# A bias matmul over 128 partitions in place of 3, in a graph network with residual and layer norm

## The chip, the cores and the metric

One core of a Trainium2 chip runs the kernel. The metric is the device time of one execution in microseconds (us); the kernel before takes 808.49 us, the median of 3 runs (808.38 to 808.59).

## What is computed

There are 100,000 nodes with 128 features each (`x`) and 25,000 edges (`src`, `dst`), sorted by `dst`. Cut to what matters, the reference is:

```python
edge_input = concatenate([x[src], x[dst]], axis=-1)
h = relu(edge_input @ msg_w1 + msg_b1)
message = h @ msg_w2 + msg_b2
messages = segment_sum(message, dst, num_segments=N)
u = relu(concatenate([x, messages], axis=-1) @ upd_w1 + upd_b1)
y = x + u @ upd_w2 + upd_b2
out = (y - mean(y)) / sqrt(var(y) + 1e-5)
```

The output bias `upd_b2` is the one that this change is about. Nodes without an edge have messages of zero, so every node is first computed without messages, and the rows of nodes that have edges are written over afterwards.

## The kernel before

The nodes are cut into 49 groups of 2048 rows (the first is shifted so that all have the same size), the edges into 49 groups of 512. Group g holds 16 node rows and 4 edge rows in each partition. The first five groups are written out, the others run in a loop of four groups. Buffers of what is loaded are rings of four groups (`RING`), so a buffer is used again four groups later. Every engine runs its own list in order, and semaphores with counts tie them.

In each group, and on each engine:

- SyncE (SP) waits for the buffer of `node_x` to be free and loads 1 MB of it (`load_x`, L231), loads the indices `src_i` and `dst_i` (`load_ends`, L244 and L248) and a row of marks (`load_same`, L254), then stores the group of four before (`store`, L268). That store waits until ScalarE and VectorE have normalised that group (`act_normed`, `dve_normed`).
- GpSimd (POOL) issues twelve indirect DMAs: four gathers of `src_x` (L809, no bounds check), four of `dst_x` (L814, with one), and four scatters (L820) that write the edge rows of the group five before to `out`. A scatter waits, through `nodes_stored`, for the store of the node rows of the next group to have landed.
- TensorE (PE) turns 512 rows at a time with four transposes (L360), multiplies them by weights that are split in a high and a low part (`product`, three matmuls of 512 columns: L366, L367, L369), and makes the output rows with `rows_out` (L404, four f32 matmuls of 128x128, each of which is two instructions). Four node quarters (0 to 3) and the edge rows give five such outputs a group. `message` is L426.
- Ahead of each `rows_out` a matmul puts the bias into the bank (`bias_out`, L390, bf16, 512 columns): the stationary tile is `ones`, the moving one is `b_parts`, whose three rows are the bias as a sum of three bf16 values, and the four products are added to it. It runs 245 times (49 groups of 5). For the edge rows it stands ahead of `node_pre` of quarter 0, for the others just ahead of their L404.
- ScalarE (ACT) copies the turned rows out (L492), applies the relus (L499 for nodes, L505 for the edge rows, L528 for the messages' hidden layer), adds the bias to the message (L536) and normalises most rows (L518).
- VectorE (DVE) computes the low part of each turned copy (`low_part`, L602, which frees the turned bank), adds `x` to the outputs (`residual`, L617), takes statistics (L622), normalises some rows (L642), and once a group sums the messages along the edges with a scan (`sum_edges`, L666) and adds them to the pre-activation (`edge_update`, L675).

The order on DVE within group g is: low part 0, residual 3 of the group before, low part 1, its edge residual, low part 2, residual 0, low parts src and dst, residual 1, a run of L642, low part 3, residual 2, a run of L642, the scan, `edge_update`. The edge residual writes `edge_z`, a ring of four, so it first waits for the scatter of the group four before:

```python
if what == "edge":
    if not isinstance(g, int) or g >= RING:
        dve.wait_ge(scattered[q], 16 * QUAD * (use(i, r) - 1))
```

At the start, the three rows of `b_parts` are written by three small DMAs of SP (L305) from `b_split`, which lies in one partition.

Of the kernel before, what the change touches and what calls it, by code (L numbers as in the profile page):

```python
# [10 lines left out]
BF16 = mybir.dt.bfloat16  # L11
I32 = mybir.dt.int32

P = 128
QUAD = 4
W = QUAD * P
# [27 lines left out]
def gnn_resnorm(nc, x, src, dst, msg_w1, msg_b1, msg_w2, msg_b2, upd_w1, upd_b1, upd_w2, upd_b2, out):  # L44
# [25 lines left out]
    with ExitStack() as ctx:  # L70
        def sb(name, shape, dt=F32):
            return ctx.enter_context(nc.sbuf_tensor(name, shape, dt))

        def sem(name):
            return ctx.enter_context(nc.semaphore(name))

        def sems(name):
# [18 lines left out]
        b_h, b_msg2, b_fold, b_u, eps = (sb(n, [P, 1]) for n in ("b_h", "b_msg2", "b_fold", "b_u", "eps"))  # L96
        b_row = sb("b_row", [1, 3, P])
        b_split = sb("b_split", [1, 3, QUAD, P], BF16)
        b_parts = sb("b_parts", [3, W], BF16)
        ones = sb("ones", [3, P], BF16)  # L100
        zeros_i = sb("zeros_i", [1, P], I32)
        ends_i = sb("ends_i", [1, 2 * P], I32)

# [49 lines left out]
        checks_in = sem("checks_in")  # L153
        waits_passed = sem("waits_passed")
        ident_made, pads_made, edges_ready = (sem(n) for n in ("ident_made", "pads_made", "edges_ready"))
        consts_made, split_made, rest_made, parts_in = (
            sem(n) for n in ("consts_made", "split_made", "rest_made", "parts_in"))
        set_pe, set_act = sem("set_pe"), sem("set_act")
        x_in, z_stored = sems("x_in"), sems("z_stored")
        src_i_in, dst_i_in, same_in = sems("src_i_in"), sems("dst_i_in"), sems("same_in")  # L160
# [53 lines left out]
        def whole(a):  # L214

            return a.rearrange("(p c) -> p c", p=P)
# [8 lines left out]
        def _(sp):  # L225
# [75 lines left out]
            load_bias(b_h, msg_b1, message_weights_in)  # L301
            sp.dma_start(all_before[:, :], whole(dst_pad[0:E_PAD])).then_inc(before_in, 16)
            sp.wait_ge(split_made, 3)
            for k in range(3):
                sp.dma_start(b_parts[k:k + 1, :], b_split[:, k, :, :].rearrange("a q f -> a (q f)")).then_inc(parts_in, 16)  # L305
            load_ends(0, 1)
# [496 lines left out]
        def _(pool):  # L803
# [78 lines left out]
                pool.wait_ge(rewritten, done + 64)  # L882

            pool.memset(zeros_i[:, :], 0).then_inc(pads_made, 1)
            pool.memset(ends_i[:, 0:P], -1).then_inc(pads_made, 1)
            pool.memset(ends_i[:, P:], N).then_inc(pads_made, 1)
            pool.memset(ident[:, :], 0.0).then_inc(ident_made, 1)
# [67 lines left out]
```

## Time and profile before

| | |
|---|---|
| median of 3 runs | 808.49 us |
| the profiled execution | 808.8 us, of which the span is 807.3 |
| PE busy | 762.1 us (94%) |
| DVE busy | 710.5 us (88%) |
| ACT busy | 678.2 us (84%) |
| POOL busy | 581.4 us (72%) |
| DMA queues, share of 16 engines | 38.9% and 15.7% |

A timeline row reads: start in us from the span's start, duration in us, engine, line of the kernel, operation, output tile <- input tiles, shape, and how many instructions of a kind the row merges; in brackets the idle time of the engine just before it and what ended it. "issue" means that the profile shows nothing that the engine waited for. PE is the matmul itself, PEld the load of its stationary tile. Matmuls overlap, since a duration reaches from the first column's entry to the last one's exit: the distance from start to start tells what one costs in a row of them.

### The profile page before, as it was taken

Reading aid. Unit: us, or ns where it says so; the run is one execution under the profiler, and the core shown is the slowest. Engines: PE = TensorE matmul, PEld = TensorE weight load, DVE = VectorE, ACT = ScalarE, POOL = GpSimd, SP = SyncE. Lnnn points to the kernel's source line nnn. Section 1 sums busy time; section 2 is a strip of 40 time slices with the busy share of each in tenths; the row PEclk is TensorE's granted clock in tenths of the full one; section 3 lists DMA queues with packets and bytes.
Section 4 is the critical chain, followed back from the end, with each engine's and each line's share of the span. In section 5 each row is a group of like instructions: output and inputs, shape, how many; then the busy total and the mean of one; then the engine's idle time right before and its main releaser. Section 6 shows DMA issues by size and latency. Waiting matters only on the chain. (4 is left out here: it accounts for less than half of the span.)

```text
span 807.3 us, 18075 instructions
## 1 busy us (share of the span) xinstructions
PE 762.1 (94%) x4515; PEld 571.2 (71%) x4515; DVE 710.5 (88%) x1607; ACT 678.2 (84%) x1417; POOL 581.4 (72%) x599
## 2 busy tenths in 40 slices
PE   3999999999999999999999999999999999999940
PEld 2777777777777777777777777777777777777720
DVE  3889989999998998998999899999899999989970
ACT  2688988989898898898898989889889898998960
POOL 4775777777777777777777777777777777777334
PEclk9999999999999999999999999999999999999985
DMA  5656456556546645645654664664565565464140
GB/s 178 182 145 211 161 192 226 174 166 228 195 160 211 218 160 200 224 165 179 229 183 157 225 208 157 206 226 157 194 225 171 168 230 192 160 210 158 75 174 27
DMA packets 56235, 147.47 MB, mean 183 GB/s; under 512 B 26764, under 2 KB 34070, under 8 KB 43803
## 3 DMA queue, kind: packets, MB, share of 16 engines
q1 hardware_dynamic: 37401, 110.30, 38.9%
q0 software_dynamic: 18816, 36.97, 15.7%
q8 instruction: 7, 0.11, 0.1%
q14 instruction: 11, 0.09, 0.0%
HBM read 84.71 MB, written 64.30 MB: 185 GB/s over the span
## 5 line engine op out<-in xcount | busy, mean ns | idle before, releaser
L518 ACT ACTIVATE node_z<-node_z,shift,scale 128x128 f32<-128x128 f32 x723 | 297.1, 483 | 0.8 <-DVE shift L635 0.8
L820 POOL DMA_INDIRECT out<-edge_z,out_i x196 | 194.7, 993 | 81.4 <-issue 74.4
L809 POOL DMA_INDIRECT src_x<-in_x,src_i x196 | 188.3, 961 | 74.7 <-issue 58.9
L814 POOL DMA_INDIRECT dst_x<-in_x,dst_i x196 | 197.2, 1006 | 59.8 <-issue 58.5
L404 PE MATMUL out_ps<-w_out,node_u 128*128 128x128 f32 x1568 | 227.0, 288 | 0.0
L404 PEld LDWEIGHTS out_ps<-w_out,node_u 128*128 128x128 f32 x1568 | 189.7, 191 | 44.5 <-issue 44.2
L602 DVE TENSOR_TENSOR node_xT<-turned_ps,node_xT 128x512 fp32r<-128x512 f32 x196 | 134.3, 685 | 53.8 <-ACT node_xT L492 50.4
L622 DVE BATCH_NORM_STATS2 stats<-node_z 128x6 f32<-128x256 f32 x392 | 150.2, 425 | 0.1
L499 ACT ACTIVATE node_u<-pre_ps,b_u 128x512 f32<-128x512 f32 x196 | 133.2, 680 | 9.7 <-PE pre_ps L369 2.7
L617 DVE TENSOR_TENSOR node_z<-out_ps,node_x 128x512 f32<-128x512 f32 x196 | 133.7, 682 | 6.9 <-PE out_ps L404 2.1
L360 PE MATMUL turned_ps<-ident,node_x 128*128 128x128 f32 x784 | 118.6, 274 | 7.0 <-DMA node_x<-in_x 7.0
L492 ACT ACTIVATE node_xT<-turned_ps 128x512 fp32r<-128x512 f32 x196 | 116.4, 594 | 8.4 <-PE turned_ps L360 8.4
L360 PEld LDWEIGHTS turned_ps<-ident,node_x 128*128 128x128 f32 x784 | 97.3, 142 | 24.1 <-issue 7.3
L366 PE MATMUL pre_ps<-node_xT,upd_parts 128*128 128x512 f32 x196 | 110.7, 565 | 0.0
L390 PE MATMUL out_ps<-b_parts,ones 3*128 3x512 bf16 x245 | 94.3, 385 | 0.0
L369 PE MATMUL pre_ps<-node_xT,upd_parts 128*128 128x512 f32 x196 | 81.4, 415 | 0.0
L528 ACT ACTIVATE edge_h<-edge_ps,b_h 128x512 f32<-128x512 f32 x49 | 57.7, 1177 | 27.4 <-PE edge_ps L369 27.4
L367 PE MATMUL pre_ps<-node_xT,upd_parts 128*128 128x512 f32 x196 | 78.0, 398 | 0.0
L505 ACT ACTIVATE edge_u<-edge_pre,b_u 128x512 f32<-128x512 f32 x49 | 35.5, 724 | 48.7 <-DVE edge_pre L675 47.7
L390 PEld LDWEIGHTS out_ps<-b_parts,ones 3*128 3x128 bf16 x245 | 22.2, 91 | 60.5 <-issue 60.4
L642 DVE TENSOR_SCALAR edge_z<-edge_z,scale,shift 128x128 f32<-128x128 f32 x196 | 63.7, 368 | 0.0
L666 DVE TENSOR_TENSOR_SCAN summed<-same,summed,edge_m 128x512 f32<-128x512 bf16 x48 | 60.9, 1268 | 0.0
(83 smaller groups left out, 1016.4 us busy)
## 6 DMA issues: line engine op xcount, KB each, us to landing
node_x<-in_x SPq DMA_DIRECT2D x49, 1024.0 KB, 7.3
out<-node_z SPq DMA_DIRECT2D x47, 1024.0 KB, 4.9
same<-goes_on SPq DMA_DIRECT2D x49, 128.0 KB
src_x<-in_x,src_i POOLq DMA_INDIRECT x196
dst_x<-in_x,dst_i POOLq DMA_INDIRECT x196
out<-edge_z,out_i POOLq DMA_INDIRECT x196, 2.2
out<-node_z SPq DMA_DIRECT2D x2, 512.0 KB
out<-node_z SPq DMA_DIRECT2D x1, 832.0 KB
```

Of the source, the lines that this page charges most:

```text
L360: t = pe.transpose(turned_ps[:, bank, j * P:(j + 1) * P], rows[:, q, first + j, :], ident[:, :])
L390: pe.matmul(out_ps[:, bank, :], ones[:, :], b_parts[:, :], start=True, stop=False, skip_group_check=True)
L404: y = pe.matmul(out_ps[:, bank, j * P:(j + 1) * P], u[:, j * P:(j + 1) * P], w_out[:, :], start=False, stop=(j == QUAD - 1), skip_group_ch ...
L492: act.activation(to, turned_ps[:, bank, :], ACT.Copy).then_inc(turn_copied, 1)
L499: act.activation(node_u[:, k % 2, :], pre_ps[:, k % 2, :], ACT.Relu, bias=b_u[:, :]).then_inc(u_done, 1)
L518: scaled = act.activation(z, z, ACT.Identity, bias=shift[:, r % 2, b:b + 1], scale=scale[:, r % 2, b:b + 1])
L602: dve.tensor_tensor(to[:, LOW, :], turned_ps[:, bank, :], to[:, HIGH, :], ALU.subtract).then_inc(low_made, 1)
L617: dve.tensor_tensor(z, out_ps[:, bank, :].rearrange("p (j f) -> p j f", j=QUAD), rows, ALU.add).then_inc(z_done, 1)
L622: s = dve.bn_stats(stats[:, r % 2, b0 + j:b0 + j + 2, :].rearrange("p b s -> p (b s)"), z[:, j:j + 2, :].rearrange("p b f -> p f b"))
L809: pool.indirect_dma_start(src_x[:, q, j, :], None, x[:, :], bass.IndirectOffsetOnAxis(ap=src_i[:, q, j:j + 1], axis=0)).then_inc(src_gathe ...
L814: pool.indirect_dma_start(dst_x[:, q, j, :], None, x[:, :], bass.IndirectOffsetOnAxis(ap=dst_i[:, q, j:j + 1], axis=0), bounds_check=N - 1 ...
L820: pool.indirect_dma_start(out[:, :], bass.IndirectOffsetOnAxis(ap=index[:, j:j + 1], axis=0), rows[:, j, :], None, bounds_check=N - 1, oob ...
```

## The change

`b_parts` and `ones` get 128 partitions. `b_parts` is filled with zeros before its three rows arrive, and SP waits for that. `ones` is 1.0 in all 128 rows. The bias matmul is then one over 128 partitions, with 125 rows of zeros in the moving tile; its source line is unchanged. Nothing else is changed.

```diff
-        b_parts = sb("b_parts", [3, W], BF16)
-        ones = sb("ones", [3, P], BF16)
+        b_parts = sb("b_parts", [P, W], BF16)
+        ones = sb("ones", [P, P], BF16)
...
-        consts_made, split_made, rest_made, parts_in = (
-            sem(n) for n in ("consts_made", "split_made", "rest_made", "parts_in"))
+        consts_made, split_made, rest_made, parts_in, parts_cleared = (
+            sem(n) for n in ("consts_made", "split_made", "rest_made", "parts_in", "parts_cleared"))
...
             sp.wait_ge(split_made, 3)
+            sp.wait_ge(parts_cleared, 1)
             for k in range(3):
...
             pool.memset(zeros_i[:, :], 0).then_inc(pads_made, 1)
+            pool.memset(b_parts[:, :], 0.0).then_inc(parts_cleared, 1)
             pool.memset(ends_i[:, 0:P], -1).then_inc(pads_made, 1)
```

## Rows read from the trace of the kernel before

**Rows 1.** Page, part 1: busy time of each engine, its share, instructions.

```profile
PE 762.1 (94%) x4515; PEld 571.2 (71%) x4515; DVE 710.5 (88%) x1607; ACT 678.2 (84%) x1417; POOL 581.4 (72%) x599
```

**Rows 2.** Waits (total, times, longest), then the timeline of PEld around one L390.

```profile
PEld out_ps L390 <- issue: 60.4, 244, 0.7
...
409.82 0.09 PEld L390 LDWEIGHTS out_ps<-b_parts,ones 3*128 3x128 bf16 x1 [0.36 <-issue]
410.13 0.97 PEld L404 LDWEIGHTS out_ps<-w_out,node_u 128*128 128x128 f32 x8 [0.23 <-issue]
```

**Rows 3.** Timeline of PE, parts of one group, with and without L390.

```profile
405.16 1.06 PE L404 MATMUL out_ps<-w_out,edge_u 128*128 128x128 f32 x8
405.97 0.48 PE L366 MATMUL pre_ps<-node_xT,upd_parts 128*128 128x512 f32 x1
...
409.50 0.39 PE L369 MATMUL pre_ps<-node_xT,upd_parts 128*128 128x512 f32 x1
409.82 0.39 PE L390 MATMUL out_ps<-b_parts,ones 3*128 3x512 bf16 x1
410.14 1.16 PE L404 MATMUL out_ps<-w_out,node_u 128*128 128x128 f32 x8
411.05 0.48 PE L366 MATMUL edge_ps<-src_xT,msg_parts 128*128 128x512 f32 x1
...
412.29 0.39 PE L369 MATMUL edge_ps<-dst_xT,msg_parts 128*128 128x512 f32 x1
412.52 0.60 PE L360 MATMUL turned_ps<-ident,node_x 128*128 128x128 f32 x4
```

**Rows 4.** Timeline of DVE and ACT, the group from 403.65 us.

```profile
403.65 0.68 DVE L602 TENSOR_TENSOR node_xT<-turned_ps,node_xT 128x512 fp32r<-128x512 f32 x1
...
406.39 0.67 DVE L617 TENSOR_TENSOR edge_z<-out_ps,dst_x 128x512 f32<-128x512 f32 x1
...
412.72 1.18 ACT L528 ACTIVATE edge_h<-edge_ps,b_h 128x512 f32<-128x512 f32 x1 [0.48 <-PE edge_ps L369]
...
414.36 0.69 DVE L602 TENSOR_TENSOR node_xT<-turned_ps,node_xT 128x512 fp32r<-128x512 f32 x1 [0.86 <-ACT node_xT L492]
...
416.76 1.27 DVE L666 TENSOR_TENSOR_SCAN summed<-same,summed,edge_m 128x512 f32<-128x512 bf16 x1
```

**Rows 5.** Timeline of POOL: the first and last of twelve, and the next.

```profile
394.72 0.99 POOL L809 DMA_INDIRECT src_x<-in_x,src_i  x1 [0.30 <-issue]
...
408.91 0.97 POOL L820 DMA_INDIRECT out<-edge_z,out_i  x1 [0.31 <-issue]
410.19 0.99 POOL L809 DMA_INDIRECT src_x<-in_x,src_i  x1 [0.30 <-issue]
```

**Rows 6.** Page, part 6: scatters, their count and us from issue to landing.

```profile
out<-edge_z,out_i POOLq DMA_INDIRECT x196, 2.2
```

**Rows 7.** Timeline of DVE's scan and of POOL beside it, at two places.

```profile
76.45 1.27 DVE L666 TENSOR_TENSOR_SCAN summed<-same,summed,edge_m 128x512 f32<-128x512 bf16 x1
...
76.65 1.88 POOL L814 DMA_INDIRECT dst_x<-in_x,dst_i  x1 [0.30 <-issue]
...
401.30 1.27 DVE L666 TENSOR_TENSOR_SCAN summed<-same,summed,edge_m 128x512 f32<-128x512 bf16 x1
...
401.10 1.00 POOL L814 DMA_INDIRECT dst_x<-in_x,dst_i  x1 [0.30 <-issue]
402.40 1.00 POOL L814 DMA_INDIRECT dst_x<-in_x,dst_i  x1 [0.30 <-issue]
```

**Rows 8.** Timeline of POOL: first gather of group 5, first scatter of group 46.

```profile
69.00 0.96 POOL L809 DMA_INDIRECT src_x<-in_x,src_i  x1 [7.21 <-PE turned_ps L360]
...
783.30 0.97 POOL L820 DMA_INDIRECT out<-edge_z,out_i  x1 [4.84 <-DVE edge_z L642]
```

**Rows 9.** Timeline of the start: a memset, and SP's first DMA behind the memsets.

```profile
1.48 0.19 POOL L887 MEMSET ident<- 128x128 f32 x1
...
4.26 0.30 SPq L282 DMA_DIRECT2D dst_pad<-ends_i  x1
```

## The prediction, on record before the changed kernel ran

> **What bounds the kernel now.** I read the busy times first [rows 1]. PE is busy for 762 of 807 us and seems to be the bound, but busy time only says that instructions were in flight. So I went on to the timeline, engine by engine, for one group near the middle. Groups repeat: from one scan of DVE to the next it is 401.30 to 416.76, or 15.46 us [rows 4, 7], and 49 such groups are 758 us of the span.
>
> PE has no wait for data worth naming in a group, but it has gaps around L390, the bias matmul. Its weight load starts 0.36 us after the load before it ended, and the next line's load another 0.23 us after its own [rows 2]; the view of waits counts 60.4 us of this before L390 alone, in 244 places. A reader is to see that the loads do not run ahead here, as they do elsewhere.
>
> DVE waits 0.86 us a group, for ACT's copy, which waits for PE [rows 4]. So DVE needs about 14.6 us of the 15.46.
>
> POOL is the engine that the busy shares hide. It is at 72%, yet from the first of its twelve indirect DMAs to the first of the next twelve it is 394.72 to 410.19, 15.47 us, with 0.30 us between each two [rows 5]. That gap stands before every one of them, so it belongs to the instruction and is no wait. POOL is as full as PE. POOL runs ahead, however: its last scatter of a group starts at 408.91 and has landed 2.2 us later, at 411.1 [rows 5, 6], and the DVE instruction that needs it, the edge residual of the next group, comes at 406.39 + 15.47 = 421.86 [rows 4]. That is a slack of 10.7 us. The gathers have more.
>
> **The change, part by part.** *PE.* From L369 to L390 it is 0.32 us from start to start, from an L369 to a transpose 0.23. From L390 to L404 it is 0.32, where 512 columns otherwise take 0.23. The eight L404 behind L390 take 0.91 until L366 starts, the eight without it 0.81 [rows 3], since their first weights are late. If all three extras go, 0.09 + 0.09 + 0.10 = 0.28 us per L390, 1.4 us per group, and 245 x 0.28 = 69 us of PE's time. The extras fit a change of the array's row setting at the way in and out: L390 alone uses 3 rows. But L390 is also the only bf16 matmul among f32 ones, and the trace doesn't separate the two. I take the rows, since PE goes from two-part f32 to other forms without a gap (405.16 to 405.97 is the plain 0.10 each) [rows 3]. The bounds are 0 and 0.28.
>
> The Trainium skill bears on both sides. TensorEngine Tiling, Key Properties: "Changing tiling mode (not just tile) drains the TensorE". By that, the full 0.28 us would go. TensorE: Matmul & The Clock Gate, Part 3 (What overlaps and what doesn't), says that a weight load overlaps a running matmul only when it uses other rows; by that a load over all rows would wait as now, and the time would stay at 808.5. The trace speaks against this second rule: the eight L404, all on the same rows, start 0.10 us apart, each with a load.
>
> *What of it reaches the group.* DVE's wait of 0.86 is the end of a chain: low part 0 at 403.65, PE up to the last L369 at 412.29, ACT's relu at 412.72, its copy, DVE's low part 3 at 414.36; from there DVE is busy until low part 0 of the next group [rows 4]. Two of the five L390 lie on it where PE doesn't wait for others, those ahead of the outputs of quarters 0 and 1 (the second is the one at 409.82). So a group shrinks by 2 x 0.28 = 0.56 us to 14.91, not by 1.4, and DVE still waits 0.30.
>
> *Then POOL.* It needs 15.47. PE and DVE gain on it until the slack is used up, and from then on DVE's edge residual waits for the scatter in every group, at POOL's pace. What is won is the slack, not the rate.
>
> *POOL and the scan.* The gather that starts at 76.65, 0.20 us into a scan, takes 1.88 us and not 1.00; it ends 0.81 us after the scan does [rows 7]. One that starts just before a scan (401.10) or more than 1.07 us into it (402.40) isn't held up. So an indirect DMA that starts at r in a scan, with 0 < r < 1.07, loses 1.07 - r. Today the scan comes once in 12 of them, at a place that costs nothing. With groups of 14.91 us eleven of POOL's DMAs (11/12 x 15.47 = 14.18) lie between scans, and after a loss the next meeting is at r = 1.07 + 14.18 - 14.91 = 0.34, a loss of 0.73 each time. Twelve DMAs then take 12/11 x 14.91 = 16.27 us, 0.80 more than today, and the slack shrinks by 1.36 a group.
>
> The Trainium skill (SBUF, State Buffer, the shared pair as "an exclusive lock, not a bandwidth split") has the same picture, that the one who comes second waits; the row of 1.88 us agrees.
>
> *The start.* POOL's gather of group 5 waits 7.21 us, until 69.00 [rows 8]. Its indices are loaded by SP behind the store of group 0, thus behind ACT's normalising in group 2. (The releaser named there, a transpose, isn't one: the transpose that it needs is three groups old.) That comes some 2.3 x 0.56 = 1.3 us earlier, and POOL's long run with it.
>
> *What is added.* One memset on POOL over 128 x 512 bf16; the nearest, 128 x 128 f32, takes 0.19 us, so 0.2 to 0.8. It delays two memsets that SP waits for, but SP comes to that wait only at 4.26 us [rows 9], nearly 3 us after them, busy with issuing until then. Without that cover it would cost its full length. `ones` grows on DVE, which waits for data then. SP's new wait stands ahead of the DMAs of `b_parts`, `src_i` and `node_x` of group 1, and is met some 10 us before SP is there. I count 0 for all three; the bounds are 0 and 0.5 us.
>
> **The sum**, against the profiled execution of 808.8 us. DVE and PE reach group 5 with 5.5 x 0.56 = 3.1 us won, POOL with 1.3, so 10.7 - 1.8 = 8.9 us of slack are left. At 1.36 a group they last 6.5 groups, in which POOL loses 6.5 x 0.80 = 5.2 us. From group 12 to 47 the pace is POOL's. Where is the scan then? The last scatter ends at E; its landing lets the edge residual start at E + 1.25; the scan follows 416.76 - 406.39 = 10.37 us later, less the 0.86 of waiting, as PE and ACT have caught up during DVE's wait: E + 10.75. In the group whose E is 408.91 + 0.97 - 15.47 = 394.41, the DMA at 402.40 is the seventh [rows 5, 7], the ninth is two steps of 1.30 later, at 405.00 or E + 10.59, and the tenth one more, at E + 11.9. The ninth is 0.16 ahead of the scan, the tenth 1.15 into it: both free, so no loss. The edge residual of group 47 comes 10.7 + 1.3 - 5.2 = 6.8 us earlier. After it POOL is no longer ahead of need, and the last group and the end win 0.56 + 0.3; the last twelve scatters, from 783.30 [rows 8], follow. In all 7.7 us: 808.8 - 7.7 = 801.1. The median lies 0.3 below the profiled execution: **801 us**.
>
> **The rivals.**
>
> *The scan meets POOL in every group* (slower). The margins above are 0.16 us on one side and 0.08 (1.15 - 1.07) on the other. If the scan comes 0.2 us earlier than I place it, the ninth DMA is caught at the start, and loses about 1.0 us in each of 35 groups: 836 us. If it comes 0.3 later, the tenth loses 0.2: 808. From 0.22 us a group on (7.7 / 35) the gain is gone. For it: one DMA of POOL nearly always starts in a scan, as they are 1.29 apart and the window is 1.07 long, so that 5 phases of 6 cost something. Against it: the place is worked out from rows. 0.17.
>
> *The gaps stay* (the change doesn't do what it says): they belong to bf16 beside f32, or to any load of other weights over rows in use. Then every start on PE stays where it is, and the time is 808.5. Half of them going (the way out but not the way in) would still use up the slack: 803. 0.13.
>
> *POOL is not held up on the way.* If the meetings in groups 5 to 12 fall beside the scan, the 5.2 us aren't lost: 796. 0.12.
>
> *POOL gives way.* If scatters aren't needed so early, the group's 0.56 counts 49 times: 27 us, 781. If PE alone were the bound, 69 us: 740. Against both stands POOL's gapless row. 0.06 together.
>
> **How the numbers follow.** My forecast, 797 to 806, has 0.52. Range: 794 takes in the rival at 796; 812 takes in no change and a small loss per group; what is left out is most of the first rival (0.13) and the last (0.06). A measurement of this kernel can tell about 0.2% (1.6 us) from no change. Faster: 0.52 + 0.12 + 0.06, less what of the forecast ends above 806.9, plus half-gone gaps: 0.68. Same: 0.15. Slower: 0.17.
>
> **What would show it.** L390 reads 128*128 and its load has no idle time before it; L369 to L390 falls from 0.32 to 0.23, the eight L404 behind it from 0.91 to 0.81. DVE's groups take 14.9 us up to about group 12 and 15.45 after, and there the edge residual has an idle time of about 0.5 us ended by the scatter. POOL's list has DMAs of 1.7 us in groups 5 to 12 and none after. I am wrong if L390's gaps stay, if POOL has gaps other than 0.30 in the middle, or if long DMAs go on to the end.

## The result, and the profile after

The changed kernel takes 812.51 us (median of 5 runs, 810.86 to 815.33), the kernel before 808.49 us (5 runs, 808.38 to 808.66). The ratio is 1.0053, with a 95% interval of 1.0032 to 1.0073: slower, where 801 us and a gain were forecast. The profiled execution took 815.33 us, the longest of the five, so its rows add up to a time 2.8 us above the median. In the sections below, line numbers of the kernels with `parts_cleared` are one above those of the rows of before (L391 is the bias matmul, L618 the residual, L667 the scan, L821 the scatter).

Busy times of the changed kernel (page, part 1); its span is 813.8 us, 6.5 more than before:

```profile
PE 719.5 (88%) x4431; PEld 574.2 (71%) x4515; DVE 708.8 (87%) x1607; ACT 676.4 (83%) x1417; POOL 601.7 (74%) x600
```

PE has lost 43 us of busy time and the kernel is slower all the same; POOL has gained 20 us with the same DMAs [rows 1]. (84 of the 245 bias matmuls have no record in this trace, so PE's figure is somewhat low.)

*PE around one bias matmul.* Timelines of PE and PEld, the counterpart of [rows 2, 3]:

```profile
405.75 0.39 PE L370 MATMUL pre_ps<-node_xT,upd_parts 128*128 128x512 f32 x1
405.99 0.39 PE L391 MATMUL out_ps<-b_parts,ones 128*128 128x512 bf16 x1
406.21 1.05 PE L405 MATMUL out_ps<-w_out,node_u 128*128 128x128 f32 x8
407.10 0.60 PE L361 MATMUL turned_ps<-ident,src_x 128*128 128x128 f32 x4
...
405.98 0.10 PEld L391 LDWEIGHTS out_ps<-b_parts,ones 128*128 128x128 bf16 x1 [0.27 <-issue]
405.99 1.09 PEld L405 LDWEIGHTS out_ps<-w_out,node_u 128*128 128x128 f32 x8
```

From start to start it is 0.24 and 0.22 us where it was 0.32 and 0.32, and the eight L405 take 0.89 us up to a transpose, where a kernel that keeps the gaps (64 rows, below) takes 1.00. The gaps are gone. The idle time of PEld before L391 is left in 61 places (17.0 us, where 244 had 60.4), and it costs PE nothing there.

*The free groups* (DVE's edge residual doesn't wait for a scatter). DVE's scans at 119.07 and 134.01, DVE's wait for ACT between them, and POOL over the same stretch:

```profile
119.07 1.27 DVE L667 TENSOR_TENSOR_SCAN summed<-same,summed,edge_m 128x512 f32<-128x512 bf16 x1
...
131.61 0.69 DVE L603 TENSOR_TENSOR node_xT<-turned_ps,node_xT 128x512 fp32r<-128x512 f32 x1 [0.57 <-ACT node_xT L493]
...
134.01 1.27 DVE L667 TENSOR_TENSOR_SCAN summed<-same,summed,edge_m 128x512 f32<-128x512 bf16 x1
...
119.49 1.61 POOL L810 DMA_INDIRECT src_x<-in_x,src_i  x1 [0.30 <-issue]
...
133.06 0.99 POOL L810 DMA_INDIRECT src_x<-in_x,src_i  x1 [0.30 <-issue]
134.36 1.70 POOL L810 DMA_INDIRECT src_x<-in_x,src_i  x1 [0.31 <-issue]
```

A group takes 14.94 us here. Once a group POOL starts a DMA about 0.3 to 0.4 us into the scan, and it takes 1.6 to 1.8 us in place of 0.95. POOL's run of gathers begins at 67.95 (69.00 before, [rows 8]).

*The late landings.* SP, POOL and DVE around the scatter of 180.43:

```profile
176.07 0.36 SPq L268 DMA_DIRECT2D out<-node_z  x1
177.10 0.34 SPq L231 DMA_DIRECT2D node_x<-in_x  x1
...
180.43 1.71 POOL L821 DMA_INDIRECT out<-edge_z,out_i  x1 [0.30 <-issue]
...
187.42 0.69 DVE L618 TENSOR_TENSOR edge_z<-out_ps,dst_x 128x512 f32<-128x512 f32 x1 [2.24 <-DMA out<-edge_z,out_i]
```

DVE's edge residual starts 6.99 us after the scatter's start, where a landing of 2.2 us had it possible at 2.3; SP's 1 MB store and 1 MB load were issued 4.36 and 3.33 us ahead of that scatter. From 115.64 to 292.87 the last scatter of every group lands 3.2 to 7.6 us after its start; from 325.60 on it is 2.2 to 2.7 us in nearly all.

*The locked groups* (it does). From about 325 us on, DVE's edge residual waits for the scatter in every group. Over the whole run the view of waits puts 36 of these waits down to the scatter, 38.4 us (total, times, longest); then DVE and POOL in one such group:

```profile
DVE edge_z L618 <- DMA out<-edge_z,out_i: 38.4, 36, 2.2
...
406.72 0.69 DVE L618 TENSOR_TENSOR edge_z<-out_ps,dst_x 128x512 f32<-128x512 f32 x1 [1.01 <-DMA out<-edge_z,out_i]
...
413.91 0.69 DVE L603 TENSOR_TENSOR node_xT<-turned_ps,node_xT 128x512 fp32r<-128x512 f32 x1 [0.21 <-ACT node_xT L493]
...
416.31 1.27 DVE L667 TENSOR_TENSOR_SCAN summed<-same,summed,edge_m 128x512 f32<-128x512 bf16 x1
...
404.18 0.97 POOL L821 DMA_INDIRECT out<-edge_z,out_i  x1 [0.30 <-issue]
405.46 0.99 POOL L810 DMA_INDIRECT src_x<-in_x,src_i  x1 [0.31 <-DMA src_i<-src_pad]
...
415.76 1.04 POOL L821 DMA_INDIRECT out<-edge_z,out_i  x1 [0.30 <-DVE edge_z L643]
417.10 1.28 POOL L821 DMA_INDIRECT out<-edge_z,out_i  x1 [0.30 <-issue]
```

The scan starts at 416.31, and the tenth DMA after the scatter of 404.18, itself a scatter, starts 0.79 us into it and takes 1.28 us, not 0.99. That repeats: the scans stand 0.61 to 0.96 us ahead of that scatter in nearly all groups from 325 to 690 us.

So POOL loses 18.9 us from its gather of group 5 to that of group 48 (67.95 to 752.91 is 684.96 us; before, 69.00 to 735.07 was 666.07). Of these, 10.4 fall in the 15 groups up to 310.70 (16.18 us a group against 15.49), 7.5 in the next 26 (15.78 a group), the rest in the last two. Less the 1.05 us of its earlier start, the gather of group 48 comes 17.8 us later. The slack of 10.7 us absorbs most of that: the last edge residual of a full group is at 769.54 where it was at 762.12, 7.4 us later. From there to the end it is 0.9 us less than before, which gives the 6.5 us of the span.

### The profile page after: what moved, and what is told of

It reads as the page before. It is cut to its first block and busy times, and to the rows that moved or that the text cites. A ratio compares the mean times of both kernels' runs of the same rounds, so it can differ in the third digit from the quotient of the medians.

```text
span 813.8 us, 17993 instructions
## 1 busy us (share of the span) xinstructions
PE 719.5 (88%) x4431; PEld 574.2 (71%) x4515; DVE 708.8 (87%) x1607; ACT 676.4 (83%) x1417; POOL 601.7 (74%) x600
## 5 line engine op out<-in xcount | busy, mean ns | idle before, releaser
L821 POOL DMA_INDIRECT out<-edge_z,out_i x196 | 208.3, 1063 | 70.7 <-issue 56.7
L810 POOL DMA_INDIRECT src_x<-in_x,src_i x196 | 192.5, 982 | 71.6 <-issue 53.1
L815 POOL DMA_INDIRECT dst_x<-in_x,dst_i x196 | 199.2, 1016 | 59.8 <-issue 57.6
L405 PE MATMUL out_ps<-w_out,node_u 128*128 128x128 f32 x1568 | 211.7, 278 | 6.8 <-ACT node_u L500 1.3
L405 PEld LDWEIGHTS out_ps<-w_out,node_u 128*128 128x128 f32 x1568 | 203.2, 192 | 19.8 <-ACT node_u L500 15.4
L618 DVE TENSOR_TENSOR node_z<-out_ps,node_x 128x512 f32<-128x512 f32 x196 | 132.9, 678 | 1.5 <-PE out_ps L405 1.5
L367 PE MATMUL pre_ps<-node_xT,upd_parts 128*128 128x512 f32 x196 | 114.9, 586 | 0.0
L370 PE MATMUL pre_ps<-node_xT,upd_parts 128*128 128x512 f32 x196 | 82.9, 423 | 24.9 <-DVE node_xT L603 24.9
L368 PE MATMUL pre_ps<-node_xT,upd_parts 128*128 128x512 f32 x196 | 77.9, 398 | 0.0
L370 PEld LDWEIGHTS pre_ps<-node_xT,upd_parts 128*128 128x128 f32 x196 | 37.0, 189 | 52.6 <-DVE node_xT L603 45.8
L618 DVE TENSOR_TENSOR edge_z<-out_ps,dst_x 128x512 f32<-128x512 f32 x49 | 33.7, 688 | 41.8 <-DMA out<-edge_z,out_i 38.4
L391 PE MATMUL out_ps<-b_parts,ones 128*128 128x512 bf16 x161 | 62.0, 385 | 0.0
L667 DVE TENSOR_TENSOR_SCAN summed<-same,summed,edge_m 128x512 f32<-128x512 bf16 x48 | 60.8, 1267 | 0.0
```

The lines of the kernel that those rows point to most:

```text
L370: return pe.matmul(to, weight[HIGH], xT[:, LOW, :], start=False, stop=stop)
L405: y = pe.matmul(out_ps[:, bank, j * P:(j + 1) * P], u[:, j * P:(j + 1) * P], w_out[:, :], start=False, stop=(j == QUAD - 1), skip_group_ch ...
L618: dve.tensor_tensor(z, out_ps[:, bank, :].rearrange("p (j f) -> p j f", j=QUAD), rows, ALU.add).then_inc(z_done, 1)
L810: pool.indirect_dma_start(src_x[:, q, j, :], None, x[:, :], bass.IndirectOffsetOnAxis(ap=src_i[:, q, j:j + 1], axis=0)).then_inc(src_gathe ...
L815: pool.indirect_dma_start(dst_x[:, q, j, :], None, x[:, :], bass.IndirectOffsetOnAxis(ap=dst_i[:, q, j:j + 1], axis=0), bounds_check=N - 1 ...
L821: pool.indirect_dma_start(out[:, :], bass.IndirectOffsetOnAxis(ap=index[:, j:j + 1], axis=0), rows[:, j, :], None, bounds_check=N - 1, oob ...
```

## The experiments

**Theory.** The gaps at the bias matmul are a change of the array's rows, and they do shorten the group by 0.56 us; what gives it back is POOL, whose indirect DMAs are held up by the scan in every group, first in the free ones, then, more mildly, in the locked ones; late landings of the scatters make it worse. **Rivals:** the wider matmul itself or the new memset costs time somewhere; POOL's length, not its meetings with the scan, sets the end; the late landings alone do it.

### The message stays in PSUM

The scan then reads one operand from SBUF and one from PSUM. ACT adds the message's bias in place, and PE waits for the scan before it writes the bank again. The same edit went into the changed kernel and into the kernel before.

```diff
-                wait(pe, m_done, g)
+                wait(pe, sum_done, g)
...
-                act.activation(edge_m[:, :], edge_ps[:, 1, :], ACT.Identity, bias=b_fold[:, :]).then_inc(m_done, 1)
+                act.activation(edge_ps[:, 1, :], edge_ps[:, 1, :], ACT.Identity, bias=b_fold[:, :]).then_inc(m_done, 1)
...
-                dve.tensor_tensor_scan(summed[:, r % 2, :], same[:, r % RING, :], edge_m[:, :],
+                dve.tensor_tensor_scan(summed[:, r % 2, :], same[:, r % RING, :], edge_ps[:, 1, :],
```

In the changed kernel:

> The changed kernel, with the message and its bias left in the PSUM bank by ScalarE (in place), so that the scan of VectorE reads one operand from SBUF and one from PSUM in place of two from SBUF; TensorE's next message waits for the scan. Theory A (the scan with two SBUF operands shuts out POOL's indirect DMAs that start in it): no gather or scatter of POOL in the middle lasts over 1.1 us, POOL takes 15.45 us per group, groups take 14.9 us until the slack of 10.7 us is used up after about 18 of them, and the time is 796 to 799 us. Theory B (POOL's DMAs are lengthened by traffic, or by the wider matmul, whatever the scan reads): long ones of 1.1 to 1.9 us go on, one in each group, and the time stays at 812.5.

In the kernel before:

> The kernel before, with the same edit of the message (PSUM in place of SBUF). Theory A: in the kernel before the scan meets POOL's DMAs where it costs nothing, so the time stays at 808.5 within 1 us. Theory B: the same. It prices the edit itself; a gain of over 2 us here would say that PSUM in place of SBUF is worth something by itself.

Measured: 796.16 us (795.74 to 796.91) in the changed kernel, 0.985 of the kernel before (0.9834 to 0.9867), and 809.02 us in the kernel before, 1.0008 (0.9998 to 1.0018). So the edit alone is worth nothing, and with the 128 rows it turns +0.5% into -1.5%. Timelines of DVE and POOL in the changed kernel with the edit:

```profile
298.76 1.27 DVE L666 TENSOR_TENSOR_SCAN summed<-same,summed,edge_ps 128x512 f32<-128x512 bf16 x1
...
298.80 0.97 POOL L820 DMA_INDIRECT out<-edge_z,out_i  x1 [0.30 <-issue]
...
406.36 1.26 DVE L666 TENSOR_TENSOR_SCAN summed<-same,summed,edge_ps 128x512 f32<-128x512 bf16 x1
...
407.15 0.97 POOL L820 DMA_INDIRECT out<-edge_z,out_i  x1 [0.30 <-issue]
```

DMAs that start 0.04 and 0.79 us into a scan take 0.97 us; 39 of POOL's DMAs start in the first 1.07 us of a scan in this kernel, and they take 0.94 to 1.01 us. POOL's groups are 15.47 us from 67.97 to 733.30, without a loss. Its scatters land late as well, the last of a group 4.1 to 5.7 us after its start in every group from 298.80 to 716.57. So late landings alone make DVE wait but don't lengthen POOL's groups, which rules out the third rival. What takes the 796 us up from what PE and DVE alone would need is now POOL's rate, as the forecast had it: the free groups last to about 285 us, and then the edge residual waits for scatters. The rule of the Trainium skill (SBUF — State Buffer, Who interferes with whom) is that a DVE instruction with at most one SBUF input, outside its two-port modes, doesn't contend with GpSimd; these rows agree.

### Where the 128 rows count

The bias matmul over 128 rows ahead of the outputs of quarters 0 and 1 only, over three rows elsewhere; and the other way round.

```diff
-                pe.matmul(out_ps[:, bank, :], ones[:, :], b_parts[:, :], start=True, stop=False, skip_group_check=True)
+                n = P if what in (0, 1) else 3
+                pe.matmul(out_ps[:, bank, :], ones[0:n, :], b_parts[0:n, :], start=True, stop=False, skip_group_check=True)
```

> The changed kernel, but only the bias matmuls of node quarters 0 and 1 (2 of 5 a group) run over 128 rows, the other three over 3 rows. Theory A (only these two lie on the chain from VectorE's low part 0 by TensorE and ScalarE to its low part 3): groups 6 to 8 take 14.93 us as in the changed kernel, and the time is 811 to 814. Rival (TensorE's own sum of work sets the group): with 2 of 5 gaps gone the groups take 15.47 less 0.22, so 15.25, and the time is under 810.

With `n = 3 if what in (0, 1) else P`:

> The reverse: the bias matmuls of node quarters 2 and 3 and of the edge rows (3 of 5 a group) run over 128 rows, those of quarters 0 and 1 over 3. Theory A: these three are not on the chain, groups stay at 15.45 to 15.47 us and the time at 808 to 809. Rival (TensorE's sum of work sets the group): groups of 15.14 us in the free stretch, and the time moves as in the changed kernel, to 810 or more.

Measured: 811.91 us, ratio 1.005 (1.0033 to 1.0066), with free groups of 14.92 to 14.93 us; and 808.87 us, ratio 1.0007 (0.9997 to 1.0016), with groups of 15.47 to 15.49 throughout. Two of the five bias matmuls carry all of the 0.56 us, and all of the slowdown. The other three leave the group as it was. It also clears the memset and the new wait, which both kernels have: with them the second is at 1.0007.

### How many rows it takes

`ones[0:64, :]` and `b_parts[0:64, :]`:

> The bias matmul over 64 rows. Theory (what costs the gaps is a change of the array's row setting, and 64 rows are not yet the setting of the others): the gaps around the bias matmul are those of the kernel before, 0.32 us from the matmul ahead and 0.32 to the next, and the time is 808 to 809.5. Rival (any number of rows that isn't tiny does): gaps as in the changed kernel, 0.23 and 0.21, and 812.

96 in place of 64:

> The changed kernel with the bias matmul over 96 rows, two of the partitions' padding blocks of zeros fewer than 128. Theory that the matmuls overlap their neighbours' loads only where they span all 128 rows or share one setting of the rows: if 96 rows need the same setting as 128, the gaps around the bias matmul are those of the changed kernel (0.22 to 0.24 us) and the time is 811 to 815; if only 128 rows avoid the switch, they are those of the kernel before (0.31 to 0.32 us) as with 64 rows, and the time is 808 to 810.

Measured, once each: 809.45 and 812.81 us. PE around one bias matmul, with 64 rows and with 96:

```profile
406.75 0.39 PE L370 MATMUL pre_ps<-node_xT,upd_parts 128*128 128x512 f32 x1
407.07 0.39 PE L392 MATMUL out_ps<-b_parts,ones 64*128 64x512 bf16 x1
407.39 1.16 PE L406 MATMUL out_ps<-w_out,node_u 128*128 128x128 f32 x8
408.39 0.60 PE L361 MATMUL turned_ps<-ident,src_x 128*128 128x128 f32 x4
```

```profile
407.51 0.40 PE L370 MATMUL pre_ps<-node_xT,upd_parts 128*128 128x512 f32 x1
407.75 0.39 PE L392 MATMUL out_ps<-b_parts,ones 96*128 96x512 bf16 x1
407.98 1.06 PE L406 MATMUL out_ps<-w_out,node_u 128*128 128x128 f32 x8
408.79 0.48 PE L367 MATMUL edge_ps<-src_xT,msg_parts 128*128 128x512 f32 x1
```

64 rows have the gaps of three (0.32 and 0.32 us), 96 rows those of 128 (0.24 and 0.23), and the eight L406 of the latter take the 0.81 us forecast, up to a product, where it was 0.91 [rows 3]. The type is bf16 in all four, so it is the rows. That also closes the rival that the gaps belong to bf16 beside f32. The Trainium skill (TensorEngine Tiling (Array Packing), Tiling Modes, with Key Properties) has tilings of 32, 64 and 128 rows, and a drain when the tiling changes; that 64 rows pay and 96 don't agrees with it. Its other rule, that a load waits for running matmuls on the same rows (TensorE: Matmul & The Clock Gate, Part 3), would have left the gaps at 128 rows; the measured 0.24 and 0.22 us decide against it here.

### Two scatters of four

Every second scatter of a group is left out, so POOL has ten DMAs a group; the output lacks those edge rows. In the changed kernel and in the kernel before.

```diff
-                for j in range(QUAD):
+                for j in range(0, QUAD, 2):
...
-                                            bounds_check=N - 1, oob_is_err=False).then_inc(done, 16)
+                                            bounds_check=N - 1, oob_is_err=False).then_inc(done, 32)
```

> The changed kernel with two of the four scatters of edge rows a group left out (columns 1 and 3; their rows of the output are left as the node pass stored them). POOL then issues 10 indirect DMAs a group, 12.9 us. Theory A (in the changed kernel POOL is the bound, at 12 DMAs plus what the scan costs it, and the chain over VectorE is the next, at 14.92 us): groups take 14.92 us up to the end, no idle time of VectorE is ended by a scatter, and the time is 774 to 777: 26 us under its counterpart without the change. Rival (POOL isn't the bound; the wide matmul itself or the clock cost the time): no more than 10 us under 812.

> The kernel before with the same two scatters a group left out. Theory A (before, POOL and TensorE's chain are both at 15.47 us a group, so that relief of POOL alone brings nothing in the loop): groups stay at 15.47, and only the last twelve scatters become six, 6 x 1.28 = 7.7 us: 800 to 802. Rival (POOL alone was the bound before): groups under 15.3 us, under 795.

Measured: 775.67 us (775.15 to 776.01), 0.9595 (0.9579 to 0.9611) of the kernel before, and 802.33 us (802.2 to 802.44), 0.9923 (0.9907 to 0.994), 0.3 above the range that I had given. With two scatters fewer each the two kernels differ by 26.7 us, about 48 x 0.56 = 26.9: with POOL out of the way, what PE gained counts in every group. The groups of the changed one are 14.90 to 14.99 us, those of the other 15.46 to 15.53, so before the change PE's chain alone held them there too, and relief of POOL brought only a shorter end. In the wide one no edge residual waits for a scatter, and POOL has idle time again:

```profile
387.15 1.27 DVE L667 TENSOR_TENSOR_SCAN summed<-same,summed,edge_m 128x512 f32<-128x512 bf16 x1
...
402.10 1.27 DVE L667 TENSOR_TENSOR_SCAN summed<-same,summed,edge_m 128x512 f32<-128x512 bf16 x1
...
404.75 1.03 POOL L821 DMA_INDIRECT out<-edge_z,out_i  x1 [2.36 <-issue]
```

### A small store

SP's store of the node rows in the loop writes only the first of a partition's 16 rows, 64 KB in place of 1 MB, so the output lacks the others.

```diff
-                sp.dma_start(rows, node_z[:, q]).then_inc(z_stored[q], 16)
+                sp.dma_start(rows[:, 0:1], node_z[:, q, 0:1]).then_inc(z_stored[q], 16)
```

> The changed kernel, where the store of a group's node rows in the loop writes only the first of 16 rows of each partition (64 KB in place of 1 MB; the others of the output are left out). Theory A2 (the late landing of scatters, 4 to 7.6 us after issue in groups 9 to 19, comes from their standing behind the store and the load that SP issues at about the same time): the landing stays near 2.2 to 3 us, VectorE's waits for a scatter begin at group 11 or 12 and not at 9, POOL's long DMAs stay, and in the second half a group takes 15.5 to 15.65 us in place of 15.78: 804 to 808 us. Rival (landing is slowed by POOL or by the load of node rows alone): landings stay late and the time within 2 us of 812.

Measured: 803.81 us (803.72 to 804.56), ratio 0.9944 (0.9928 to 0.9961), 0.2 below the range. The late landings shrink to four groups and 5.6 us at most, and the edge residual first waits at 214.67 us, not at 170.49. From there on every group is the same; DVE and POOL in one:

```profile
401.84 0.69 DVE L618 TENSOR_TENSOR edge_z<-out_ps,dst_x 128x512 f32<-128x512 f32 x1 [0.81 <-DMA out<-edge_z,out_i]
...
411.43 1.28 DVE L667 TENSOR_TENSOR_SCAN summed<-same,summed,edge_m 128x512 f32<-128x512 bf16 x1
...
399.49 0.97 POOL L821 DMA_INDIRECT out<-edge_z,out_i  x1 [0.30 <-issue]
...
412.39 1.12 POOL L821 DMA_INDIRECT out<-edge_z,out_i  x1 [0.30 <-issue]
```

The tenth DMA starts 0.96 us into the scan and takes 1.12 us; a group is 15.60 us, to within 0.03. POOL's run from the gather of group 5 to that of group 48 is 676.3 us (67.59 to 743.88), 8.7 shorter than in the changed kernel. That the medians differ by 8.7 us too (812.51 and 803.81) is chance, as the profiled spans differ by 11.5 us (813.8 and 802.3): 8.7 are POOL's run, 0.4 its earlier start and 2.5 the end, which the small stores shorten as well. So of the 8.7 us between the medians some 6 belong to the late landings, an estimate: 8.7 less the 2.5 and the 0.4. POOL still loses 10.2 us here (676.3 against 666.07): 0.13 in each of about 35 locked groups, which is 4.6, and 5.6 before them, near the forecast's 5.2. In the four groups that still land late, 3.5 to 5.6 us, the scatter starts with the 1 MB load issued between 0.2 us after it and 3.4 us before it; so the store isn't the only cause, and what the load alone does isn't shown.

### Versions that might beat both

Three orders of issue on top of the message in PSUM. In the first SP loads a group's edge lists ahead of its nodes:

```diff
+                    load_ends(i, r)
                     load_x(i, r)
-                    load_edges(i, r)
+                    load_same(i, r)
                     store(i, r - RING)
```

> The kernel that keeps the message in PSUM (796.16 us), with SP's issues in the loop in another order: the two edge lists of a group ahead of its 1 MB load of nodes. There gather 5 started at 67.97 because its list, issued at 57.35 behind the load (56.29) and the store (55.22), landed at 67.05. Theory: POOL's 12 DMAs of 15.47 us a group are what the later groups wait for, so what counts is when the first scatter starts (78.20). With the list landed by 63 to 65 the eight gathers end at 74 to 75, and the scatter then waits for the store issued at 70.34 that landed at 75.26: it starts at 75.5 to 76.3, 1.9 to 2.7 us earlier, and the time is 793.5 to 794.5. Rival: the loads themselves are late then and nothing is gained, 796.

In the second POOL's scatters stand between the two kinds of gathers:

```diff
-            def gather(i, r):
+            def gather(i, r, between=lambda: None):
...
+                between()
                 pool.wait_ge(dst_i_in[q], 16 * use(i, r))
...
-                gather(i, r)
-                scatter_if_stored(i, r - PEEL)
+                gather(i, r, lambda: scatter_if_stored(i, r - PEEL))
```

> The kernel that keeps the message in PSUM (796.16 us), with POOL's scatters of a group put between the gathers by source and those by destination, in place of behind both. Theory: the first scatter starts when the store of 70.34 has landed (75.26), at 75.4 to 76.2 in place of 78.20, and POOL waits about 2.4 us ahead of it; each later group's scatters stand 2 to 2.8 us earlier against the groups, and the time is 793.5 to 794.5. Rival: the gathers by destination, now 5.2 + 2.4 us later, are waited for by PE's transposition of them in the last groups, 796 to 800.

The third has both edits:

> Both orders at once: the lists ahead of the nodes' load, and the scatters between the gathers. Theory: the first scatter is still bound by the store that landed at 75.26, so this gives no more than either alone, 793.5 to 794.5; only if the store lands earlier here is it below 793.

Measured: 794.87 us (794.19 to 795.32), ratio 0.983 (0.9814 to 0.9847); 798.15 us (797.74 to 799.11), 0.9876 (0.986 to 0.9893); 797.52 us (796.68 to 797.78), 0.9863 (0.9846 to 0.9879). POOL at its first scatter in the first version, then POOL, and PE's waits, in the second:

```profile
71.71 1.00 POOL L815 DMA_INDIRECT dst_x<-in_x,dst_i  x1 [0.31 <-issue]
76.69 1.03 POOL L821 DMA_INDIRECT out<-edge_z,out_i  x1 [3.99 <-issue]
```

```profile
71.75 0.94 POOL L809 DMA_INDIRECT src_x<-in_x,src_i  x1 [0.30 <-issue]
76.74 1.01 POOL L821 DMA_INDIRECT out<-edge_z,out_i  x1 [4.04 <-issue]
...
PE turned_ps L360 <- DMA dst_x<-in_x,dst_i: 10.3, 29, 0.5
```

In the first, the gathers start at 62.76, but the scatter starts 1.4 us after the store that it waits for has landed (75.27), where I had allowed 0.2 to 1.0; it is 1.5 us earlier than in the version without this edit, and the time falls by 1.3, a little less than forecast. In the second the rival won, and earlier than it said: the gathers by destination come so late that PE waits for them in 28 groups from 336 us on (and once at the start), not in the last groups only. The third is as the second, 3 us over the range that was forecast for it. The first is the fastest of all, 13.6 us under the kernel before.

## Why the prediction was wrong

*What bounds the kernel, and PE's part: right.* POOL and PE were both full, the gaps were a change of rows, they went in full, and two of five reach the group: 14.92 to 14.94 us where 14.91 was forecast. With two scatters fewer this is seen over the whole run.

*The free groups: right.* The meeting is at about 0.35 us into the scan (0.34 forecast), a group of POOL takes 16.2 us (16.27), and its run starts 1.05 us earlier (1.3). DVE's wait for ACT is 0.4 to 0.6 us where 0.30 was forecast.

*Failed step 1: "its landing" at 2.2 us throughout, and with it "from group 12 to 47 the pace is POOL's".* The value of 2.2 is a median of before, where the scatter's place against SP's store and load is fixed. The shorter group moves SP's transfers past the scatters. During that passage a scatter lands up to 7.6 us after its start, the edge residual waits from 170.49 on although some 2.5 us of slack are left (the scatter of 164.23 lands 6.1 us after its start, not 2.2; without its wait of 1.54 us the residual would have started at 168.95), and DVE's scans move about, so POOL goes on losing: 10.4 us by 310.70, where 5.2 were forecast in all. The small store takes most of the late landings away and is 8.7 us faster, of which some 6 are theirs. They cost POOL time only through the scan: with the message in PSUM they are as late, and POOL loses nothing.

*Failed step 2: "E + 10.75", the scan's place in the locked groups, and the "no loss" that follows from it.* With E = 404.18 + 0.97 = 405.15, the edge residual is at E + 1.57 (E + 1.25 forecast) and the scan 9.59 us behind it (9.51), at E + 11.16; the tenth DMA is at E + 11.95 (E + 11.9). It stands 0.79 us into the scan, where 1.15 was forecast and 1.07 needed. An error of 0.41 us, most of it in the landing and the 0.11 us from landing to start, decides a loss of 0.3 us in each of 26 groups, 7.5 us. Even in the small store's steady groups, with a landing of 2.2 us, the meeting is at 0.96 and costs 0.13 a group.

*Both in the sum.* The term that they change is POOL's loss, 5.2 us in the sum and 18.9 measured. With that, and 1.05 in place of 1.3, the sum is 10.7 + 1.05 - 18.9 + 0.86 = -6.3, a loss of 6.3 us where the profiled executions differ by 6.5.

*The rival.* That the scan meets POOL in every group was priced at 808 us for a scan 0.3 us later. It was 0.41 later, and the price 0.29 us a group in place of 0.2, in 26 locked groups and not 35; with the landings on top it gave 812.5. So the mechanism was named, and its size came out by terms that the rival didn't have. Its chance of 0.17 was too low for margins of 0.16 and 0.08 us on either side of a place that was summed from several terms.

*The rest.* The memset and the wait show no cost that these runs can tell from none. The end won 0.9 us, as forecast (0.56 + 0.3).

## What to carry to other kernels

When an engine that is full for its own reasons is held up by an instruction of another one, a faster group changes the phase between them, and the loss per meeting matters more than the gain per group: work out how wide the costly window is as a share of the spacing, and give the meeting that chance. A landing time read where two queues keep a fixed distance holds for that distance only; if the change shifts one queue past another, take the worst case as the range's end. Where a full engine limits a gain, the second edit (here one operand moved to PSUM) may be worth nothing alone and all of the gain together.

## What the runs showed that I had not expected

- A bias matmul over 96 rows starts 0.24 and 0.23 us from its neighbours over 128, as one over 128 does (0.24 and 0.22); one over 64 has the 0.32 and 0.32 us of one over 3.
- A scatter whose start falls within about 1 us of SP's 1 MB store and load lands 5.4 to 7.6 us later, not 2.2 (the changed kernel at 115.64, the one with the message in PSUM from 159.53 to 205.96), and it is still 4 to 7 us when these were issued 3 to 5 us ahead of it.
- A DMA of POOL that starts between 0.03 and 1.01 us into a scan with both operands in SBUF ends 0.75 to 0.82 us after the scan, wherever it started; two that started 0.01 us into one took 0.97 us (227.32 and 275.33). With one operand in PSUM all take their plain 0.94 to 1.01 us.
